# Attention and feed-forward of an adaLN layer: two programs made one, with feed-forward blocks between the last attention steps

### What is the reference?

```python
x = hidden_states                                   # 4 x 256 x 512, float32
mod = (silu(c) @ wmod).reshape(4, 6, 1, 512)        # wmod 512 x 3072
sa, ca, ga, sb, cb, gb = (mod[:, i] for i in range(6))
ga = (2 * (ga >= 0) - 1) * maximum(abs(ga), 0.25)   # gb likewise
h = layernorm(x) * (1 + ca) + sa
x = x + ga * attention(h)   # 32 heads, 8 kv heads, D 128, chunks of 128 rows with a carried
                            # decayed state; rotary q, k; decay from softplus(h @ Win.T);
                            # rms norm of y, times gate * sigmoid(gate); @ Wo.T
h = layernorm(x) * (1 + cb) + sb
x = x + gb * ((silu(h @ w_gate.T) * (h @ w_up.T)) @ w_down.T)   # inner width 1376
```

### What does the change do?

One program block holds both halves of the layer; `tail` and `block_ffn` go away. In the last group, tiles 4 to 7 are written out by hand on each engine, in an order of their own. The second layer norm is done in five sets of tiles, (0, 1), (2, 3), (4, 5), (6), (7); three feed-forward half blocks (`FFN` 0 to 2: the first half, rows of tiles 0 to 3, of inner tiles 0, 1 and 2) are placed among the attention steps of tile 7 and the norm of tiles 4 to 7. Inner tiles 0 and 1 are loaded and split a second time at the end for their second half. Gate and up products have one PSUM bank each instead of two. All six rows of `mod` are computed ahead of the first group: each matmul of a row writes 32 columns of its own (`LANE`), and a second matmul with `sel` adds the four parts while turning them; the gates are bounded in the turned form (16 elements a partition) and stored with single elements as descriptors. GpSimd takes the residual of tiles 0 to 4, VectorE of 5 to 7. In tiles 4 to 7, the sum of squares over a head goes through one 128x512 float32 tile and one float32 matmul instead of an add of halves and split parts. The splits of the feed-forward weights move from VectorE to ScalarE (high) and GpSimd or VectorE (low). The buffers lie over ones of the attention that are no longer used.

```diff
-POOL_TILES = 7
+POOL_TILES = 5
+FIRST_W = 2
+W_ORDER = list(range(IT)) + list(range(FIRST_W))
+FFN = [(i, it, half) for i, it in enumerate(W_ORDER)
+       for half in ((0,) if i < FIRST_W else (1,) if i >= IT else (0, 1))]
+LAST_OF = {i: max(e for e, f in enumerate(FFN) if f[0] == i) for i in range(len(W_ORDER))}
+EARLY_E = 3
+POOL_W = 3
+TILE = 4 * HID
+LN_SETS = ((0, 2), (2, 2), (4, 2), (6, 1), (7, 1))
+POOL_SETS = 2
+D_FIRST = 3
...
-        def groups(engine, step, tail):
+        def groups(engine, step, between):
 
 
             with engine.Fori(0, KVH - 1) as g:
                 for t in range(NT):
                     step(g, t, True, True, True)
-            for t in range(NT):
-                if t < 4:
-                    step(KVH - 1, t, True, True, False)
-                else:
-                    tail(KVH - 1, t)
+            for t in range(4):
+                step(KVH - 1, t, True, True, False)
+                between(t)
...
+            sp.wait_ge(rows_ready, 2 * KT)
+            load_mod(GA)
+            load_mod(GB)
+            load_head(0, 1)
+            sp.wait_ge(norm.turned, NT)
+            load_mod(SB)
+            load_mod(CB)
+            for j in range(2, GRP):
...
+            sp.wait_ge(guard, GUARD_END)
+            for i in range(2):
+                sp.dma_start(modrow[i].rearrange("(m p) -> p m", p=P),
+                             gate_T[:, i].rearrange("p b k -> p (b k)"),
+                             allow_slow_non_contiguous=True).then_inc(rows_stored, 16)
...
-            def weights(m, k):
-                return wmod[m][k] if m == GB else wmod[m][:, k]
-            def mod_row(m):
-                pe.wait_ge(mod_loaded[m], 16 * KT if m == GB else 16)
+            def mod_rows(m):
+                pe.wait_ge(mod_loaded[m], 16)
                 for k in range(KT):
-                    last = nc.tensor.matmul(ps_rows[m], silu_c[:, k * B:(k + 1) * B], weights(m, k),
-                                            start=k == 0, stop=k == KT - 1)
-                last.then_inc(rows_ready, 1)
-            def mod_turn(dest, source, count):
-                pe.wait_ge(rows_copied, count)
-                for i in range(2):
-                    for k in range(KT):
-                        last = nc.tensor.transpose(dest[:, i, k], source[:, i, k * P:(k + 1) * P],
-                                                   ident[0:B, 0:B])
+                    nc.tensor.matmul(ps_rows[m][k * LANE:(k + 1) * LANE], silu_c[:, k], wmod[m][:, k],
+                                     start=True, stop=True).then_inc(rows_ready, 1)
+            def mod_turn(slot):
+                pe.wait_ge(rows_copied, slot + 1)
+                part = mod_part[slot % 2]
+                for k in range(KT):
+                    last = nc.tensor.matmul(ps_modT[:, slot, k], part[:, k * P:(k + 1) * P], sel[:, 0:B],
+                                            start=True, stop=True)
...
+            pe.wait_ge(norm.hf_done, NT)
+            mod_rows(GA)
             q_block(0, -3)
             softplus_turn()
+            pe.wait_ge(kT_done, 1)
+            mod_rows(GB)
             g_block(0, -3, 0, KT)
+            mod_turn(2)
+            mod_rows(SB)
             q_block(0, -2)
+            mod_turn(3)
+            mod_rows(CB)
             g_block(0, -2, 0, KT)
             pe.wait_ge(ones_done, 1)
             cumulative()
+            pe.wait_ge(guard, 2)
+            mod_turn(4)
             q_block(0, -1)
+            mod_turn(5)
             g_block(0, -1, 0, KT)
+            pe.wait_ge(late_modT_done, 2)
...
-            def tail(g, t):
-                b, c = t // 2, t % 2
-                if t == 4:
-                    scores(g, t)
-                    mod_row(GA)
-                    out_product(g, t)
-                y_product(g, t)
-                if c == 0:
-                    cross_scores(g, t)
-                    scores(g, t + 1)
-                if t == 4:
-                    kv_batch(g, b)
+            def square_sum_whole(g, t):
+                pe.wait_ge(sq_done, g * 8 + (t + 1))
+                pe.wait_ge(lnss_done, g * 8 + t)
+                nc.tensor.matmul(ps_ss[:], ones[:].bitcast(F32), sq_whole[:], start=True, stop=True)\
+                    .then_inc(ss_ready, 1)
+            def ln_turn(s):
+                first, count = LN_SETS[s]
+                pe.wait_ge(xn2_done, first + count)
+                if s == 1:
+                    pe.wait_ge(hf2_done, 1)
+                bank = (pairs[0], pairs[0], pairs[1], ps_s[:].unsqueeze(1), ps_y[:].unsqueeze(1))[s]
+                for c in range(count):
+                    for k in range(KT):
+                        last = nc.tensor.transpose(bank[:, c, k * P:(k + 1) * P],
+                                                   xn2[:, (first + c) % 4, k * P:(k + 1) * P], ident)
+                last.then_inc(turned2, 1)
+            def ffn_gate(e):
+                i, it, half = FFN[e]
+                who, count = (0, i + 1) if i < POOL_W else (1, i + 1 - POOL_W)
+                pe.wait_ge(whi_done, i + 1)
+                pe.wait_ge(wlo_done[who], count)
+                if half == 0:
+                    pe.wait_ge(lo2_done[0], POOL_SETS)
+                    pe.wait_ge(hf2_done, 2)
                 else:
-                    pe.wait_ge(lnss_done, g * 8 + t)
-                if t == 5:
-                    k_turn(g, b)
-                    pe.wait_ge(guard, 2)
-                    mod_row(CB)
-                if t == 7:
-                    mod_row(GB)
-                square_sum(g, t)
-                if t == 5:
-                    scores(g, t + 1)
-                if t > 4:
-                    out_product(g, t)
-                if t == 5:
-                    mod_row(SB)
-                if t == 7:
-                    mod_turn(ps_late_modT, late_rows, 4)
-            groups(pe, step, tail)
-            out_product(KVH - 1, NT)
+                    pe.wait_ge(lo2_done[1], len(LN_SETS) - POOL_SETS)
+                if e > 0:
+                    pe.wait_ge(gate_used, e)
+                ffn_product(ps_g, i % 2, half, 0).then_inc(gate_ready, 1)
+            def ffn_up(e):
+                i, it, half = FFN[e]
+                if e > 0:
+                    pe.wait_ge(prod_done, e)
+                ffn_product(ps_q, i % 2, half, 1).then_inc(up_ready, 1)
+            def ffn_product(bank, s, half, u):
+                cut, cols = slice(half * HALF, (half + 1) * HALF), slice(u * P, (u + 1) * P)
+                for k in range(KT):
+                    last = three_products(nc.tensor, bank, w_hi[:, s, k, cols], w_lo[:, s, k, cols],
+                                          hT_hi[:, k, cut], hT_lo[:, k, cut], k == 0, k == KT - 1)
+                return last
...
+            groups(pe, step, lambda t: None)
+            g = KVH - 1
+            scores(g, 4)
+            cross_scores(g, 4)
+            pe.wait_ge(kv_split, KVH)
+            pe.wait_ge(kT_done, g * 4 + 3)
+            kv_chunk(g, 2, 0)
+            kv_chunk(g, 2, 1)
+            y_product(g, 4)
+            pe.wait_ge(prob_done, g * 8 + 5)
+            scores(g, 5)
+            out_product(g, 4)
+            square_sum_whole(g, 4)
+            pe.wait_ge(zz_done, g * 8 + 5)
+            y_product(g, 5)
+            ln_turn(0)
+            square_sum_whole(g, 5)
+            k_turn(g, 2)
+            pe.wait_ge(prob_done, g * 8 + 6)
+            scores(g, 6)
+            cross_scores(g, 6)
+            out_product(g, 5)
+            ln_turn(1)
+            pe.wait_ge(prob_done, g * 8 + 7)
+            scores(g, 7)
+            pe.wait_ge(zz_done, g * 8 + 6)
+            y_product(g, 6)
+            out_product(g, 6)
+            square_sum_whole(g, 6)
+            pe.wait_ge(zz_done, g * 8 + 7)
+            y_product(g, 7)
+            ffn_gate(0)
+            ffn_up(0)
+            square_sum_whole(g, 7)
+            out_product(g, 7)
+            ffn_gate(1)
+            out_product(g, 8)
+            ffn_up(1)
+            ln_turn(2)
+            ln_turn(3)
+            ffn_gate(2)
+            ln_turn(4)
+            ffn_up(2)
+            for e in range(EARLY_E, len(FFN)):
+                ffn_gate(e)
+                ffn_up(e)
+            pe.wait_ge(alo_done, len(FFN))
+            for k in range(IT):
+                pe.wait_ge(dlo_done, k + 1)
+                down_product(0, k)
+                down_product(1, k)
+            for t in range(2, NT):
+                pe.wait_ge(res_scaled, t - 1)
+                for k in range(IT):
+                    down_product(t, k)
...
+            def squares_whole(g, t):
+                act.wait_ge(y_ready, g * 8 + (t + 1))
+                act.wait_ge(ss_ready, g * 8 + t)
+                nc.scalar.activation(sq_whole[:], ps_y[:], ACT.Square).then_inc(sq_done, 1)
...
+            groups(dve, step, lambda t: None)
+            g = KVH - 1
+            ln_stats(0)
+            gate(g, 3)
+            ln_stats(1)
```

(220 more changed lines are left out.)

728 lines of the change are left out of this document (327 added, 401 removed).

### What does the profiler show before the change?

The page is one execution under the profiler, slowest core; times in us unless marked ns, Lnnn a source line. Parts: engine busy times, 40 slices in busy tenths (PEclk is TensorE's granted clock), DMA queues, the critical chain, the costliest instruction groups (busy, mean ns, idle before and its releaser), DMA issues. The chain is left out here.

```text
span 1098.7 us, 14605 instructions
## 1 busy us (share of the span) xinstructions
PE 1045.7 (95%) x4680; PEld 808.4 (74%) x4680; DVE 816.6 (74%) x1585; ACT 696.6 (63%) x1368; POOL 224.2 (20%) x140
## 2 busy tenths in 40 slices
PE   5879999999999999999999999999997859999898
PEld 1657777777777777877777777787774349888786
DVE  5777887888888788878888887887878785444412
ACT  3448877887787788778878787877874434222300
POOL 3412212222211131122222112211323410000000
PEclk9989999999999999999999999999998969999999
DMA  6122301310131122013101311220123231111011
GB/s 226 55 67 80 112 20 38 100 53 19 38 115 39 33 85 91 19 38 115 38 19 38 126 44 40 77 76 19 45 72 135 76 129 45 57 38 58 29 39 38
DMA packets 37464, 70.89 MB, mean 65 GB/s; under 512 B 2936, under 2 KB 19576, under 8 KB 35520
## 3 DMA queue, kind: packets, MB, share of 16 engines
q1 hardware_dynamic: 36720, 70.16, 19.8%
q10 hardware_dynamic: 720, 0.43, 0.1%
HBM read 68.33 MB, written 2.24 MB: 64 GB/s over the span
## 5 line engine op out<-in xcount | busy, mean ns | idle before, releaser
L1373 POOL TENSOR_TENSOR q_sin<-q_sin,cst 128x512 f32<-128x512 f32 x64 | 88.9, 1388 | 311.7 <-ACT q_sin L764 311.7
L1213 DVE SCALAR_TENSOR_TENSOR prob<-ps_s,scal,dec 128x128 f32<-128x128 f32 x256 | 71.9, 343 | 77.6 <-PE ps_s L670 77.6
L1361 POOL TENSOR_TENSOR dec<-dec,future 128x1024 f32<-128x1024 f32 x31 | 74.5, 2402 | 265.9 <-ACT expg L783 265.9
L54 PE MATMUL ps_q<-hT_hi,wq_hi 128*128 128x512 f32 x256 | 125.5, 490 | 3.3 <-DVE q_cos L1023 2.5
L54 PE MATMUL ps_o<-wo_hi,z_hi 128*128 128x512 f32 x260 | 103.8, 399 | 2.5 <-DVE z_lo L49 2.4
L54 PE MATMUL ps_gt<-hT_hi,wg_hi 128*128 128x512 f32 x256 | 103.8, 405 | 2.0 <-DVE sg L1043 2.0
L56 PE MATMUL ps_o<-wo_hi,z_lo 128*128 128x512 f32 x260 | 103.4, 398 | 0.0
L55 PE MATMUL ps_o<-wo_lo,z_hi 128*128 128x512 f32 x260 | 103.2, 397 | 0.0
L56 PE MATMUL ps_q<-hT_hi,wq_lo 128*128 128x512 f32 x256 | 101.2, 395 | 0.0
L55 PE MATMUL ps_gt<-hT_lo,wg_hi 128*128 128x512 f32 x256 | 101.1, 395 | 0.0
L56 PE MATMUL ps_gt<-hT_hi,wg_lo 128*128 128x512 f32 x256 | 100.7, 393 | 0.0
(11 more groups left out here) (251 smaller groups left out, 2737.6 us busy)
## 6 DMA issues: line engine op xcount, KB each, us to landing
dec<-gT_dram SPq DMA_DIRECT2D x32, 512.0 KB, 5.5
raw_q<-wq_in SPq DMA_DIRECT2D x32, 256.0 KB, 2.7
raw_g<-wg_in SPq DMA_DIRECT2D x32, 256.0 KB, 2.9
raw_o<-wo_in SPq DMA_DIRECT2D x8, 1024.0 KB, 6.9
raw_pair<-wkv_in SPq DMA_DIRECT2D x8, 512.0 KB, 4.7
raw_pair<-wgu_in SPq DMA_DIRECT2D x6, 512.0 KB, 3.2
raw_gu<-wgu_in SPq DMA_DIRECT2D x5, 512.0 KB, 3.4
qT<-wmod_in SPq DMA_DIRECT2D x2, 1024.0 KB, 6.9
```

The source lines that it names most:

```text
L54: pe.matmul(out, w_hi, x_hi, start=first, stop=False)
L1213: last = nc.vector.scalar_tensor_tensor(prob[:, h], ps_s[:, h * P:(h + 1) * P], scal[:, tile, 1, h:h + 1], dec[:, tile // 2 % 2, h, tile % ...
L1361: nc.gpsimd.tensor_tensor(cells, cells, future[:].unsqueeze(1).broadcast_to([P, GRP * CPB, CHUNK]), ALU.add).then_inc(mask_done, 1)
L1373: nc.gpsimd.tensor_tensor(q2, q2, sinT, ALU.mult).then_inc(qsin_done, 1)
```

### How fast was the old version?

| what | value |
|---|---|
| time, median of 3 runs | 1100.27 us (1097.45 to 1101.43) |
| the profiled execution: its own time, its span | 1100.45 us, 1098.7 us |
| TensorE matmul busy | 1045.7 us, 95% of the span |
| VectorE busy | 816.6 us, 74% |
| ScalarE busy | 696.6 us, 63% |
| GpSimd busy | 224.2 us, 20% |
| mean granted TensorE clock | 0.979 |

### What did the forecast say?

TensorE was taken to bound the kernel nearly everywhere, with VectorE setting the pace in the changed last tiles. Gains of 25 and 3 us there, less 6 us in front, made 22 us net: 1078 us, range 1066 to 1092.

### What happened to the run time?

Faster: a run takes 1.2% less time than it did.

The changed kernel takes 1085.29 us (median of 4, 1084.24 to 1088.19) where the kernel before takes 1099.13 us (1097.45 to 1101.43, now of 4): 13.8 us less, a ratio of 0.9877 (95% interval 0.9848 to 0.9906). The forecast was 1078 us, in a range of 1066 to 1092. The profiled execution has a span of 1082.4 us, 16.3 us less than the one before.

The account below looks back on a forecast made before the run.

Parts of the forecast that it names:

- 28 us in the last tiles: Last attention tiles: three half blocks done near 901 instead of about 926 us, 25 us, plus 3 us for one mod row.
- 6 us in front: Ahead of the first group: 6 us lost to the moved rows of mod and 4 MB more of early loads.
- VectorE sets the pace of the last tiles: From 836 us: VectorE's 66.4 us become about 64 and set the time until the second half is normalised, near 901 us.
- The terms for guards (6 us less), squares (6 less) and residuals (3 more): VectorE's work in the last tiles: about 6 us of guards and 6 us of squares go, about 3 us of residuals come.
- The rows of mod as a gain: Four rows leave TensorE's late work, 14 us in all; the one just ahead of 836 us counts as 3 us won.
- The rows of mod in front: Four rows cost TensorE up to 14 us early; some falls into idle time, and 32-column pieces may overlap.
- a way to the slower side: In front: the gates' element-wise store holds up group loads by 6 us, part of a 1108 us case; slower had chance 0.07.

### Why was the prediction right on the time, and where its terms missed?

**What made the kernel faster.** The stage from the scores of the last group's tile 4 to the end of the third feed-forward half block fell from 97.8 to 64.2 us. With the half blocks put back behind the attention it takes 73.8 us and the whole kernel 0.7% longer (ratio 0.9949 to the kernel before instead of 0.9877); with the norm of tiles 0 to 3 put back too it takes 81.7 us and the kernel is 0.3% slower than before (1.0031). So 9.6 of the 33.6 us come from half blocks run among the attention steps, which is the largest single cause found, 7.9 us from the first half's norm run there, and 16.1 us from the rest: the new order of the attention steps, the leaner sum of squares, one program instead of two, splits moved between engines, and rows and guards of mod moved away. These last, cut in the kernel before, brought 0 us in the time (1.0009 and 1.0000) and at most 2.7 us in a trace; in the new order, where VectorE has less idle time, they were not tried. Which of the rest gives the 16.1 us is open. The traces show one candidate: VectorE's busy time in the stage fell from 74.4 to 58.0 us. Gone are 6.2 us of bounding the gates, 6.1 us of adding and splitting squares, and 3.1 us for the high part of the probabilities and 3.3 us for weights that other engines now split; added are, among others, 5.1 us for normalising, 1.18 us a tile instead of 0.54. Less work on VectorE alone is not enough, though: 7 us less of it in the old order left the time where it was.

**What was paid back: 16.2 us.** 9.1 us by the store of the bounded gates, 3.6 us by GpSimd's residual ahead of its last rotary multiply, 3.5 us ahead of the first group (1.7 to 5.8 us over all traces). With the store moved to the last group the kernel takes 1079.75 us (0.9814). With the residual moved behind the multiply the wait of 3.4 us is gone, but 1.4 us of it come back in the last tiles, and the time (0.9855) is not clearly another. 33.6 less 16.2 less 1.2 us at the end is the 16.3 us of the spans; the medians show 13.8.

**The time: inside the range, its centre 7 us too low.** The forecast of 22 us won was 28 us in the last tiles less 6 us in front. 33.6 us were won and 16.2 us paid back: both terms were too small, by 6 and by 10 us, and part of the one error hid part of the other, which is luck.

**VectorE sets the pace of the last tiles: right for more than half of them, with its work counted too high.** The forecast let VectorE's work set the time and had three half blocks done near 901 us, 73 us behind tile 4's scores at 827.66. They were done after 64.2 us. Counted from tile 4's scores the forecast gave VectorE 69 us (64 from 836 us on, and 4.7 ahead of it); it was busy 58.0 us. The terms for guards (6 us less), squares (6 less) and residuals (3 more) were right to 0.3 us. Left out were the high part of the probabilities and the weights' splits, 6.4 us together, which other engines took over. In the chain of work that ended last, VectorE has 25.4 of the first 35.9 us of the stage, up to the last y product. Then 18.1 us are TensorE's alone, matmul behind matmul, through two half blocks and the last two output products. In the last 10.2 us ScalarE and VectorE have 8.1 us, with the norm, splits and work for the third half block. The half blocks stand on the chain and still delay nothing: the last matmul of the last output product starts 50.9 us behind tile 4's scores with one and a half of them ahead of it, and 50.8 us without. So the two engines are about level there.

**The rows of mod as a gain: wrong, for the 3 us that entered the sum.** The forecast took 14 us of rows out of TensorE's work, let VectorE set the time where three of the four stood, and counted 3 us as won for the first one (GA), just ahead of 836 us. With three quarters of the four rows cut in the kernel before, the output product waits 2.7 us for VectorE where the GA row had been, and the time is unchanged. Where TensorE waits for VectorE, TensorE's work in these waits is free. With it gone, the granted clock from 840 to 860 us fell from 0.74 to 0.62 and an output product took 5.5 instead of 3.4 us.

**The rows of mod in front: overpriced.** The forecast gave them "up to 14 us", four rows at 3.6 us, and counted 6 us with the added loads. In pieces of 32 columns a row took 1.06 us at full clock; with 0.95 us for its turn that is 8 us for four. The whole front fell back by 3.5 us, which is not their price alone, as the first two rows of mod became shorter too (1.9 us each instead of 6.3 and 3.6). The Trainium skill, "TensorEngine Tiling (Array Packing)", section on the theoretical speedup, gives up to 4x at 32 or fewer columns; the rows give 3.60 / 1.06 = 3.4x.

**The step that failed: the 6 us lost in front, with the element-wise store left out of them.** The forecast had named the store as a way to the slower side, at 6 us, but put it at nothing in its sum. It cost 9.1 us: 6.6 us of TensorE's wait, 1.3 us of smaller slips up to the same step, and 1.2 us at the lower clock behind the wait. 8 KB in 4-byte pieces took 17.0 us, and 512 KB of decay waited behind them, 21.0 us instead of 5.6. The residual on GpSimd ahead of the rotary multiply (3.6 us) was not thought of at all: the forecast looked at what GpSimd got, not at what then stood behind it in its queue.

**The tiles whose residual VectorE took: no effect.** Two of the three given back to GpSimd left the kernel at 0.9883 of before, and the stage at 64.9 us: what VectorE no longer did, it waited for GpSimd (2.4 us).

### What carries over to other kernels?

Where one engine waits for another through a stage, work taken from the waiting engine is worth nothing (12.7 us of it brought 0), and work of a later stage put there is nearly free until it fills the waits: look for independent work to fill a stage before thinning it. A small store can cost more than a large load: count its contiguous pieces, and what is queued behind it. When an engine off the path gets more to do, ask which of its old results, now behind the new work, someone is waiting for.

### What did the runs show of the hardware that was not expected?

- 8 KB stored from 128 partitions in 4-byte pieces: 17.0 us to landing, and 4.4 us of the issuing queue for two of them, while 1024 KB in long rows landed in 4.9 us in the same stretch.
- A float32 row product of 4 matmuls over 128x512 took 3.60 us with 4 columns used each time in the same place, and 1.06 us with each matmul in 32 columns of its own, all at the full 2.4 GHz.
- With 12.7 us less work on TensorE its clock fell and 4.8 us of the saving went into slower matmuls: 0.62 granted on average (the levels are 1.2 and 2.4 GHz, 0.5 and 1.0) from 840 to 860 us with the short rows, 0.74 with the whole ones, and matmuls at 0.43 us apart instead of 0.23.
